# Four-layer GNN on one core: three units' row places per register load in layer 1, layer 2's end in groups, block counts in bf16

## The chip, the cores and the metric

One Trainium2 chip, of which the kernel uses one core. The metric is device time in microseconds (us) of one execution, the median of several runs; lower is better.

## The reference, cut to what matters

6250 nodes and 100000 edges sorted by destination, 128 features. Four pre-norm layers, each `x = x + layer(relu(layernorm(x)))`. Layer 0 sums neighbours' rows by destination and adds a small MLP. Layer 1 makes a message for every edge and sums them by source. Layer 2 is graph attention by source. Layer 3 is four-headed attention by destination.

```python
edge_index = jnp.stack([src, dst])
# layer 1, row = src, col = dst
edge_features = jnp.concatenate([h[row], h[col], edge_attr], axis=-1)
messages = softplus(edge_features @ W1 + b1) @ W2 + b2
aggregated = segment_sum(messages, row)
# layer 2
values = (g @ a_src)[src] + (g @ a_dst)[dst]          # g = h @ W
edge_e = exp(leaky(values) - max)
h_prime = segment_sum(edge_e * g[dst], src) / (segment_sum(edge_e, src) + 9e-15)
x = x + elu(h_prime)
```

## The kernel before, in words

Nodes lie in SBUF as 49 blocks of 128 (`X`, padded to `NB` = 52, 13 groups of four). Edges lie in 782 tiles of 128. A **pair** is one tile with one block that it touches; there are `PAIRS` = 830. Five pairs (`H`) are a **unit**; a segment sum is a one-hot matrix of 128x128 times the pair's 128 rows, added to the pair's block. The block and the tile of a pair are known only at run time, so an engine first loads five numbers from the table `regs` into registers and then addresses by them. `regs` has, in one row per use, block numbers at a stride of eight words and, from word `PLACES_AT` = 680, row places (the first row of a tile). Units of even and odd number take theirs from two rows of the table, 32 partitions apart.

Every engine has a program of its own, in order, and waits on semaphores. The order is written by hand; `repeat` (L79 to L90) runs a body once as straight code and then as a loop. The places that the change touches:

**The count of blocks** stands at the very start, after the first layer norm. 98 steps, each of eight tiles (`HB`): DVE compares the block of each of 8x128 sources with the numbers 0 to 48 (`block_rows`, L1465, a two-source comparison of 392 f32 elements per partition, written as bf16) and PE adds it up with a matmul against ones (`histogram`, L702). Two buffers `oh8` alternate: DVE waits in step n for PE's step n-2. Behind it on DVE stand a reduction (L1476), the clearing of the accumulator (L1491) and layer 0's segment sums, whose rows GpSimd (POOL) gathers ahead by indirect DMA into a ring of 20 (L548).

**Layer 1's second phase** (`messages1`, `message_rows`): 168 units, six (`V`) to a pass, in a ring of six buffers. Per unit SP loads five row places (`places_of`, L430), waits until the buffer is free (L434, L435), and issues five DMAs of 128 rows x 132 floats from `messages` (L437). Then DVE takes keys and payload from the rows (L1766, L1767), POOL makes five one-hots (L599), PE turns them (L891), ACT copies the turned ones out of PSUM (L1210, L1212), PE multiplies them with the node terms (L905), DVE adds (L1773, L1775), ACT does three passes of softplus (L1187 to L1189), DVE one more (L1780), PE sums up (L917), DVE adds to the accumulator (L1754). In a pass PE turns and multiplies the unit before and sums up the third one before. A place in the table is 4 x (680 + 5k) bytes from the row's start for the k-th unit of that row.

**Layer 2's end**: after the attention loop DVE divides the 52 blocks by their sums (L2016, all 128x6656 at once), takes the positive part (L2017) and the negative part (L2018), ACT takes exp of the negative part (L1302), DVE adds both and minus one (L2020) and adds that to `X` (L2021). Only then do layer 3's weights load and its statistics start.

**The table's filling** for the second phase stands in the projections of layer 1 (`source_numbers`, `source_places`, steps 3 and 4 of the dictionary `hidden`), between DVE's own work on a group.

The functions:

Of the kernel before, what the change touches and what calls it, by code (L numbers as in the profile page):

```python
# [15 lines left out]
BF16 = mybir.dt.bfloat16  # L16
I32 = mybir.dt.int32
# [18 lines left out]
H = 5  # L36
# [9 lines left out]
PLACES_AT = (UNITS // 2 + 1) * STRIDE  # L46
ITERS1 = UNITS // V
# [77 lines left out]
def gnn_kernel(nc, x, src, dst, edge_attr_128, L0_gnn_W1, L0_gnn_b1, L0_gnn_W2, L0_gnn_b2, L0_gnn_gamma,  # L125
               L0_gnn_beta, L1_gnn_W1, L1_gnn_b1, L1_gnn_W2, L1_gnn_b2, L1_gnn_U1, L1_gnn_ub1, L1_gnn_U2,
               L1_gnn_ub2, L1_gnn_gamma, L1_gnn_beta, L2_gnn_W, L2_gnn_attn, L3_gnn_weight, L3_gnn_att, out):
    with ExitStack() as ctx:
# [46 lines left out]
        regs = sb("regs", [P, PLACES_AT + UNITS // 2 * H], I32)  # L175
# [77 lines left out]
        hiT = s_shift[:, 0:W2]  # L253
        posT = payS_flat[:, 0:896]
# [170 lines left out]

        def message_rows(sp, i):

            for u in range(V):
                n = V * i + u
                _, places = nc.values_load_multi_w_load_instructions(  # L430
                    places_of(64, u % 2, V // 2 * i + u // 2), engines=[mybir.EngineType.SP], min_val=0, max_val=LASTBASE,
                    skip_runtime_bounds_check_because=IN_RANGE)
                if not first(i):
                    sp.wait_ge(s_seg1, n - V + 1)  # L434
                    sp.wait_ge(s_took, n - V + 1)  # L435
                for q in range(H):
                    sp.dma_start(ring1[u][:, q, :], messages[bass.ds(places[q], P), :]).then_inc(s_edge[u], 16)  # L437
# [635 lines left out]
        def _(act):  # L1073
# [227 lines left out]
            act.wait_ge(s_fin2, 2)  # L1301
            nc.scalar.activation(BT[:, :, :], BT[:, :, :], ACT.Exp).then_inc(s_fin2a, 1)  # L1302
# [40 lines left out]
        def _(dve):  # L1343
# [57 lines left out]

            def pairs(pe_count, order):

                for c in range(CH):
                    last = v.tensor_scalar(gbf[:, c, :], iota[:, :], rise[:, c:c + 1], None, ALU.is_gt)
                last.then_inc(s_ask0, 1)
                dve.wait_ge(s_pe0, pe_count)
                for half in range(2):
                    step(v.tensor_scalar(kpair[:, half * HP:half * HP + HP], PS[2 + half][:, 0:HP],
                                         float(TILES - 1), None, ALU.min))  # L1410
                step(v.tensor_tensor(bpair, iota[:, :], kpair, ALU.subtract))
                number_units(order)
                step(v.tensor_scalar(tmpp, kpair, float(P), float(LASTBASE), ALU.mult, ALU.min))
                place_units(order)
# [54 lines left out]
            def histogram(i):  # L1469
                for q in range(2):  # L1470
                    if not first(i):
                        dve.wait_ge(s_hist, 2 * i + q - 1)
                    block_rows(oh8[q], HB * (2 * i + q), HB)
            repeat(dve, STEPS // 2, histogram)
            dve.wait_ge(s_hist, STEPS)
            step(v.tensor_reduce(cnt_hi, PS[4][:, 0:HB * BLOCKS].rearrange("p (t h) -> p h t", h=BLOCKS), AX, ALU.add))  # L1476
# [182 lines left out]
            def source_numbers():  # L1659

                number_units(64, s_block)
                for row in (64, 96):
                    v.memset(regs[row:row + 1, STRIDE * ITERS:PLACES_AT], BLOCKS - 1)
                    v.memset(regs[row:row + 1, PLACES_AT + H * ITERS:], 0)

            def source_places():

                step(v.tensor_scalar(s_place, s_tile, float(P), float(LASTBASE), ALU.mult, ALU.min))
                place_units(64, s_place)
# [346 lines left out]
            step(v.tensor_tensor(BT[:, :, :], ACC[:, :, 0:D], spread(small[:, 6, :], NB), ALU.mult))  # L2016
            step(v.tensor_scalar(CT[:, :, :], BT[:, :, :], 0.0, None, ALU.max))  # L2017
            v.tensor_scalar(BT[:, :, :], BT[:, :, :], 0.0, None, ALU.min).then_inc(s_fin2, 1)  # L2018
            dve.wait_ge(s_fin2a, 2)
            step(v.scalar_tensor_tensor(CT[:, :, :], BT[:, :, :], -1.0, CT[:, :, :], ALU.add, ALU.add))  # L2020
            step(v.tensor_tensor(X[:, :, :], X[:, :, :], CT[:, :, :], ALU.add))  # L2021
# [190 lines left out]
```

## Time and profile before

| | |
|---|---|
| runs, median of 3 | 5110.95 us (5110.47 to 5111.21) |
| profiled execution | 5098.55 us |
| its span, first to last instruction | 5096.7 us |
| PE busy | 2899.9 us (57%) |
| DVE busy | 2994.6 us (59%) |
| ACT busy | 1407.7 us (28%) |
| POOL busy | 3514.3 us (69%) |
| layer 1's second phase, about | 2480 to 3140 us of the span |
| layer 2's end, about | 4430 to 4464 us |

No engine is busy throughout: the layers follow one another and each has its own bound. The chain of waits, followed back from the last instruction, is 37% POOL, 10% SP's queue, 9% DVE, 7% DMA, 6% PE, and 28% time in which an engine issues without a recorded wait. A share of the whole span therefore says little here; what a stage is bound by is read in a window of that stage.

### The profile page before, as it was taken

The page shows a single profiled execution, that of the slowest core. Times are in us where ns is not written, and L with a number is a line of the kernel's source. Part 1 is how long each engine was busy: PE and PEld are TensorE (multiplying, and loading weights), DVE is VectorE, ACT ScalarE, POOL GpSimd, SP SyncE. Part 2 cuts the span into 40 slices and gives each one's busy share as a digit, 9 for nine tenths or more (in the row PEclk, how much of TensorE's full clock was granted, in tenths as well). Part 3 has the DMA queues.
Part 4 walks back from the last instruction along what each step waited for, and adds up shares of the span by engine and source line. Part 5 has one row for each costly group of instructions (what it writes and reads, how often), then busy time and mean ns, then how long its engine had stood idle before and what let it go on. Part 6 is the DMA issues. An engine that isn't in the chain of part 4 may idle for free.

```text
span 5096.7 us, 89321 instructions
## 1 busy us (share of the span) xinstructions
PE 2899.9 (57%) x17877; PEld 2409.2 (47%) x17878; DVE 2994.6 (59%) x9051; ACT 1407.7 (28%) x3703; POOL 3514.3 (69%) x4308
## 2 busy tenths in 40 slices
PE   5755555553466666666688887545555555345540
PEld 1444444442366666566577776334444444334430
DVE  6775555557622222222477777666666666649995
ACT  1000000000322222222477775433333333331110
POOL 1677777773077777777788884067777777457763
PEclk7776666666788988988899999855555555558875
DMA  2111111110033333333333331021122212210001
GB/s 67 38 55 52 52 52 51 52 52 21 14 102 100 100 99 99 100 99 99 83 88 88 88 88 45 25 56 52 52 52 52 52 52 52 31 30 3 3 3 39
DMA packets 361938, 298.06 MB, mean 58 GB/s; under 512 B 82916, under 2 KB 320180, under 8 KB 361510
## 3 DMA queue, kind: packets, MB, share of 16 engines
q0 software_dynamic: 92960, 164.77, 11.8%
q1 hardware_dynamic: 264836, 131.56, 9.9%
q10 hardware_dynamic: 4098, 1.25, 0.1%
q8 instruction: 14, 0.23, 0.0%
q14 instruction: 30, 0.25, 0.0%
HBM read 230.88 MB, written 69.68 MB: 59 GB/s over the span
## 4 chain that ended last, share of the span: by engine, by line
POOL 37%; issue 28%; SPq 10%; DVE 9%; DMA 7%; PE 6%; POOLq 2%; ACT 2%; DVEq 1%; ACTq 0%
POOL mrow L548 11%; POOL rows L548 11%; SPq L437 6%; DMA messages<-mrow,pidx 6%; POOL messages L585 6%; POOL edge L652 5%; SPq L430 3%; POOL idxs L524 1%; PE PS L813 1%; POOL mrow L660 1%; POOL pidx L524 1%; DVE mrow L1438 1%; DVE CT L1465 1%; PE PS L709 1%; DVE mrow L1714 1%
## 5 line engine op out<-in xcount | busy, mean ns | idle before, releaser
L585 POOL DMA_INDIRECT messages<-mrow,pidx x830 | 816.0, 983 | 266.4 <-issue 181.4
L548 POOL DMA_INDIRECT rows<-table,idxs x840 | 805.6, 959 | 260.5 <-issue 204.1
L548 POOL DMA_INDIRECT mrow<-table,idxs x830 | 798.4, 962 | 229.4 <-issue 202.1
L836 PE MATMUL PS<-ident,onehot 128*128 128x128 f32 x830 | 235.4, 317 | 373.7 <-DVE onehot L1513 369.6
L1710 DVE TENSOR_SCALAR mrow<-pay 128x10 f32 (+1 forms) x166 | 27.3, 164 | 710.9 <-DMA messages<-mrow,pidx 710.9
L1505 DVE TENSOR_TENSOR ACC<-ACC,PS 128x129 f32 x830 | 239.8, 289 | 325.7 <-PE PS L739 230.4
L1513 DVE TENSOR_TENSOR onehot<-PS,dst_rel 128x640 f32<-128x640 f32 x474 | 386.9, 816 | 10.5
L652 POOL DMA_INDIRECT edge<-table,idxs x306 | 290.3, 949 | 86.5 <-issue 77.3
L836 PEld LDWEIGHTS PS<-ident,onehot 128*128 128x128 f32 x830 | 131.3, 158 | 403.4 <-DVE onehot L1513 198.2
L739 PE MATMUL PS<-rows,onehot 128*128 128x129 f32 x840 | 172.4, 376 | 232.7 <-DMA rows<-table,idxs 164.5
L1961 DVE SCALAR_TENSOR_TENSOR lnp<-iota,dst_rel,BT 128x128 f32<-128x128 f32 x845 | 294.7, 350 | 2.1 <-issue 1.2
L739 PE MATMUL PS<-mrow,onehot 128*128 128x129 f32 x820 | 164.4, 370 | 219.3 <-DMA mrow<-table,idxs 163.6
L905 PE MATMUL PS<-Hn,turned 128*128 x1680 | 232.3, 286 | 85.2 <-ACT turned L1210 69.5
L739 PEld LDWEIGHTS PS<-rows,onehot 128*128 128x128 f32 x840 | 152.2, 275 | 245.3 <-issue 234.4
L905 PEld LDWEIGHTS PS<-Hn,turned 128*128 128x128 f32 x1680 | 201.2, 192 | 124.6 <-issue 124.6
L1147 ACT ACTIVATE ACC<-ACC 128x6656 f32<-128x6656 f32 x1 | 5.8, 5762 | 908.0 <-DVE ACC L1591 908.0
L739 PEld LDWEIGHTS PS<-mrow,onehot 128*128 128x128 f32 x820 | 145.1, 269 | 231.8 <-issue 230.7
L879 PE MATMUL PS<-rows,onehot 128*128 128x130 f32 x840 | 211.4, 439 | 59.2 <-ACT rows L1294 37.0
L879 PE MATMUL PS<-mrow,onehot 128*128 128x130 f32 x840 | 211.4, 438 | 40.6 <-ACT mrow L1294 22.7
L837 PE MATMUL PS<-ident,edge 128*128 128x128 f32 x830 | 232.0, 311 | 0.0
L1200 ACT ACTIVATE turned<-PS 128x512 f32<-128x512 f32 (+1 forms) x249 | 113.1, 527 | 423.7 <-PE PS L837 417.7
L1200 ACT ACTIVATE rows<-PS 128x512 f32<-128x512 f32 (+1 forms) x249 | 113.1, 527 | 421.1 <-PE PS L837 406.6
(478 smaller groups left out, 8598.2 us busy)
## 6 DMA issues: line engine op xcount, KB each, us to landing
edge<-in_edge_attr_dram SPq DMA_DIRECT2D x830, 64.0 KB
rows<-messages SPq DMA_DIRECT2D x280, 66.0 KB
mrow<-messages SPq DMA_DIRECT2D x280, 66.0 KB, 1.8
pay<-messages SPq DMA_DIRECT2D x280, 66.0 KB, 1.8
rows<-table,idxs POOLq DMA_INDIRECT x840
mrow<-table,idxs POOLq DMA_INDIRECT x830, 2.5
messages<-mrow,pidx POOLq DMA_INDIRECT x830
edge<-table,idxs POOLq DMA_INDIRECT x306, 2.3
```

Source lines behind the costliest of these rows:

```text
L437: sp.dma_start(ring1[u][:, q, :], messages[bass.ds(places[q], P), :]).then_inc(s_edge[u], 16)
L548: nc.gpsimd.indirect_dma_start(rings[h // 2][:, j % R, 0:width], None, table[:, :], bass.IndirectOffsetOnAxis(idxs[:, j:j + 1], 0)).then_i ...
L585: nc.gpsimd.indirect_dma_start(messages[:, :], bass.IndirectOffsetOnAxis(pidx[:, j:j + 1], 0), mrow[:, j, :], None, bounds_check=E - 1, oo ...
L652: nc.gpsimd.indirect_dma_start(g8[:, j, :], None, table3[:, :], bass.IndirectOffsetOnAxis(idxs[:, j:j + 1], 0)).then_inc(s_row3[k], 16)
L739: last = nc.tensor.matmul(seg_ps(h, q), onehot[:, h * H + q, :], (rows, mrow)[r][:, h * H + q, 0:129], start=True, stop=True)
L836: nc.tensor.transpose(turn_ps(q)[:, 0:P], onehot[:, h * H + q, :], ident[:, :])
L837: last = nc.tensor.transpose(turn_ps(q)[:, P:2 * P], edge[:, h * H + q, :], ident[:, :])
L879: last = nc.tensor.matmul(seg_ps(h, q, 130), onehot[:, h * H + q, :], (rows, mrow)[u // 2][:, h * H + q, 0:130], start=True, stop=True)
L905: last = nc.tensor.matmul(own_ps(q), tw[:, (h * H + q) * P:(h * H + q + 1) * P], Hn[:, bass.ds(blocks[q], 1), :].rearrange("p a f -> p (a ...
L1505: last = v.tensor_tensor(to, to, seg_ps(h, q), ALU.add)
L1513: v.tensor_tensor(onehot[:, h * H:h * H + H, :], counts[:, 0:P].unsqueeze(1).to_broadcast([P, H, P]), keys.unsqueeze(2).to_broadcast([P, H ...
L1961: done(v.scalar_tensor_tensor(lnp[:, q, :], iota[:, 0:P], src_relS[:, bass.ds(H * n + q, 1)], BT[:, bass.ds(blocks[q], 1), :].rearrange("p ...
```

## The change

Three edits that do not touch one another.

1. Row places for layer 1's second phase are written in a new layout, 15 places (three units) in a slot of 16 words: units 0 to 2 of a pass in one row of the table, units 3 to 5 in the other. SP loads 15 registers at units 0 and 3 of each pass, where it loaded five at each unit. The DMAs and waits are the same.
2. Layer 2's end: the division goes by 13 groups of four blocks; ACT makes of each group `exp(min(x, 0))` with two passes (relu of -x, then exp of minus that); DVE adds the positive part to `X` in one pass over all blocks and then adds ACT's part minus one by groups.
3. The count of blocks: numbers and keys are copied to bf16 once (into `lnq` and `lnp`), the comparison has bf16 sources and a bf16 result, all with unit stride in the innermost dimension, and the order within a step is block-major instead of tile-major; the reduction reads it accordingly.

```diff
+TRIO = 3 * H
+TRIO_AT = 16
...
+        def trio_of(row, half, i):
+            row += 32 * half
+            return regs[row:row + 1, bass.ds(PLACES_AT + TRIO_AT * i, TRIO)]
...
             for u in range(V):
                 n = V * i + u
-                _, places = nc.values_load_multi_w_load_instructions(
-                    places_of(64, u % 2, V // 2 * i + u // 2), engines=[mybir.EngineType.SP], min_val=0, max_val=LASTBASE,
-                    skip_runtime_bounds_check_because=IN_RANGE)
+                if u % 3 == 0:
+                    _, places = nc.values_load_multi_w_load_instructions(
+                        trio_of(64, u // 3, i), engines=[mybir.EngineType.SP], min_val=0, max_val=LASTBASE,
+                        skip_runtime_bounds_check_because=IN_RANGE)
...
-                    sp.dma_start(ring1[u][:, q, :], messages[bass.ds(places[q], P), :]).then_inc(s_edge[u], 16)
+                    sp.dma_start(ring1[u][:, q, :], messages[bass.ds(places[H * (u % 3) + q], P), :]).then_inc(s_edge[u], 16)
...
-            act.wait_ge(s_fin2, 2)
-            nc.scalar.activation(BT[:, :, :], BT[:, :, :], ACT.Exp).then_inc(s_fin2a, 1)
+            def rise2(i):
+                act.wait_ge(s_fin2, 2 + i)
+                act.sem_inc(s_idleA, 1)
+                at = bass.ds(4 * i, 4)
+                step(nc.scalar.activation(CT[:, at, :], BT[:, at, :], ACT.Relu, scale=-1.0))
+                act.sem_inc(s_idleA, 1)
+                nc.scalar.activation(CT[:, at, :], CT[:, at, :], ACT.Exp, scale=-1.0).then_inc(s_fin2a, 1)
+            repeat(act, GROUPS, rise2, done)
...
-                    block_rows(oh8[q], HB * (2 * i + q), HB)
+                    v.tensor_tensor(oh8[q].rearrange("p t h -> p (t h)").rearrange("p (h t) -> p h t", t=HB), iotab,
+                                    hiTb[:, bass.ds(HB * (2 * i + q), HB)].unsqueeze(1).to_broadcast([P, BLOCKS, HB]),
+                                    ALU.is_equal).then_inc(s_oh8, 1)
+            v.tensor_copy(iotab, iota[:, 0:BLOCKS].unsqueeze(2).to_broadcast([P, BLOCKS, HB]))
+            step(v.tensor_copy(hiTb, hiT))
...
                 step(v.tensor_scalar(s_place, s_tile, float(P), float(LASTBASE), ALU.mult, ALU.min))
-                place_units(64, s_place)
+                place_trios(64, s_place)
...
-            step(v.tensor_tensor(BT[:, :, :], ACC[:, :, 0:D], spread(small[:, 6, :], NB), ALU.mult))
-            step(v.tensor_scalar(CT[:, :, :], BT[:, :, :], 0.0, None, ALU.max))
-            v.tensor_scalar(BT[:, :, :], BT[:, :, :], 0.0, None, ALU.min).then_inc(s_fin2, 1)
-            dve.wait_ge(s_fin2a, 2)
-            step(v.scalar_tensor_tensor(CT[:, :, :], BT[:, :, :], -1.0, CT[:, :, :], ALU.add, ALU.add))
-            step(v.tensor_tensor(X[:, :, :], X[:, :, :], CT[:, :, :], ALU.add))
+            def level2(i):
+                at = bass.ds(4 * i, 4)
+                v.tensor_tensor(BT[:, at, :], ACC[:, at, 0:D], spread(small[:, 6, at], 4), ALU.mult).then_inc(s_fin2, 1)
+            repeat(dve, GROUPS, level2)
+            dve.wait_ge(s_fin2, GROUPS + 1)
+            step(v.scalar_tensor_tensor(X[:, :, :], BT[:, :, :], 0.0, X[:, :, :], ALU.max, ALU.add))
+
+            def add2(i):
+                at = bass.ds(4 * i, 4)
+                dve.wait_ge(s_fin2a, 2 + i)
+                done(v.scalar_tensor_tensor(X[:, at, :], CT[:, at, :], -1.0, X[:, at, :], ALU.add, ALU.add))
+            repeat(dve, GROUPS, add2, done)
+            done.wait()
```

`place_trios` fills the new layout with four copies (two of 27 slots x 15 places, two of the rest), where `place_units` made two; one fill of zeros takes the place of two.

**SP's program in the loop of layer 1's second phase**, from the last DMA of a unit to the first of the next (here units 1 and 2 of a pass, even and odd buffers of the ring; ISA rows are register work). Before:

```order
L437 DMA rows<-messages 128x132
L430 ISA
L430 TENSOR_LOAD regs
L434 REGISTER_ALU
L437 ISA [waits s_took,s_seg1]
L437 DMA mrow<-messages 128x132
```

and now:

```order
L448 DMA rows<-messages 128x132
L445 REGISTER_ALU
L448 ISA [waits s_took,s_seg1]
L448 DMA mrow<-messages 128x132
L448 ISA
```

The register load and the address for it are gone between these units; they stand ahead of the waits of units 0 and 3 of a pass only.

**DVE's program at layer 2's end**, from the reciprocal of the sums to the flag for the weights of layer 3. Before:

```order
L2015 RECIPROCAL small<-small 128x52 [waits s_dve]
L2016 TENSOR_TENSOR BT<-ACC,small 128x6656 [waits s_dve]
L2017 TENSOR_SCALAR CT<-BT 128x6656 [waits s_dve]
L2018 TENSOR_SCALAR BT<-BT 128x6656 [waits s_dve]
L2020 SCALAR_TENSOR_TENSOR CT<-BT,CT 128x6656 [waits s_fin2a]
L2021 TENSOR_TENSOR X<-X,CT 128x6656 [waits s_dve]
```

and now (the rows of L92 are the loops):

```order
L2055 TENSOR_TENSOR BT<-ACC,small 128x512 [waits s_dve]
L92 UNCONDITIONAL_BRANCH
L92 ISA
L2055 ISA
L2055 TENSOR_TENSOR BT<-ACC,small 128x512
L92 REGISTER_ALU
L92 COMPARE_AND_BRANCH
L2058 SCALAR_TENSOR_TENSOR X<-BT,X 128x6656 [waits s_fin2]
L2063 SCALAR_TENSOR_TENSOR X<-CT,X 128x512 [waits s_fin2a,s_dve]
```

Two passes over all 52 blocks are gone from DVE and one wait for all of ACT's work has become a wait per group. No table load has come in on ACT between its two functions:

```order
L1311 ACTIVATE small<-small 128x52 [waits s_fin2]
L1317 ACTIVATE CT<-BT 128x512 [waits s_fin2]
L1319 ACTIVATE CT<-CT 128x512 [waits s_act]
L92 UNCONDITIONAL_BRANCH
L92 ISA
L1317 ISA [waits s_fin2]
L1317 ACTIVATE CT<-BT 128x512
L81 REGISTER_ALU
L1319 ACTIVATE CT<-CT 128x512 [waits s_act]
```

These are ACT's rows for the same place now; before there was one exp of 128x6656 after the small one.

## Rows read from the trace of the kernel before

**Rows 1.** The page: the chain's shares by engine; DMA issues, us to landing.
```profile
POOL 37%; issue 28%; SPq 10%; DVE 9%; DMA 7%; PE 6%; POOLq 2%; ACT 2%; DVEq 1%; ACTq 0%
...
mrow<-messages SPq DMA_DIRECT2D x280, 66.0 KB, 1.8
```
**Rows 2.** Phase's us, busy PE, PEld, DVE, ACT, POOL, PE clock, DMA share, GB/s.
```profile
2480.00:3140.00 660.00, 540.64 (x4200) 476.95 (x4200) 491.70 (x1681) 482.93 (x840) 578.40 (x840) 0.99 0.35 86
```
**Rows 3.** Chain of waits, 2695 to 2725 us, by line.
```profile
by line: SPq L437 53.2%; SPq L430 24.6%; issue 20.7%; SPq L434 0.7%; SPq L90 0.5%; SPq L435 0.4%
```
**Rows 4.** Chain pieces there: start us, us, what.
```profile
2709.84 1.07 SPq L430
...
2711.20 0.33 SPq L437
...
2711.72 0.33 SPq L437
...
2713.76 1.06 SPq L430
```
**Rows 5.** Register loads by line: duration ns min/median/max, first and last start.
```profile
L430 SPq TENSOR_LOAD <-regs x168: 517/1068/1091, 2475.1 to 3118.1; - x168
...
L472 SPq TENSOR_LOAD <-regs x830: 262/271/482, 302.2 to 2445.6; - x166
...
L897 PEldq TENSOR_LOAD <-regs x168: 577/582/764, 2483.5 to 3127.6; - x168
```
**Rows 6.** Chain pieces, 2660 to 2700 us: loads of three units in a row.
```profile
2690.92 0.52 SPq L430
...
2694.27 0.52 SPq L430
...
2697.78 1.07 SPq L430
```
**Rows 7.** PE in time: start us, us, line, out<-in, count [idle before].
```profile
2511.34 0.76 PE L891 MATMUL PS<-ident,onehot 128*128 128x128 f32 x5 [0.34 <-POOL onehot L599]
2512.60 1.38 PE L905 MATMUL PS<-Hn,turned 128*128 x10 [0.51 <-ACT turned L1210]
...
2525.58 0.71 PE L891 MATMUL PS<-ident,src_idx 128*128 128x128 f32 x5
```
**Rows 8.** Chain pieces in the count of blocks.
```profile
90.14 0.58 DVE CT L1465
...
90.76 0.52 PE PS L702
...
91.43 0.58 DVE CT L1465
```
**Rows 9.** DVE instructions by line: duration ns min/median/max, first and last start.
```profile
L1465 DVE TENSOR_TENSOR CT<-iota,s_shift x111: 559/567/660, 82.4 to 301.3; 128x392 bf16<-128x392 f32 x98, 128x490 bf16<-128x490 f32 x13
...
L1485 DVE TENSOR_SCALAR edge<-Hn x39: 416/427/661, 154.5 to 4532.8; 128x512 f32 x35, 128x512 f32<-128x512 f32 x4
...
L1889 DVE TENSOR_TENSOR BT<-BT,lnp x12: 682/684/692, 3226.6 to 3233.3; 128x512 f32 x11, 128x512 f32<-128x512 f32 x1
```
**Rows 10.** POOL in time: the first gather of layer 0 behind the full ring.
```profile
159.83 0.95 POOL L548 DMA_INDIRECT rows<-table,idxs  x1 [27.47 <-PE PS L739]
```
**Rows 11.** Chain pieces at layer 2's end.
```profile
4429.98 7.10 DVE BT L2016
...
4444.43 5.76 ACT BT L1302
4450.21 7.10 DVE CT L2020
4457.34 7.09 DVE X L2021
```
**Rows 12.** ACT instructions by line, as in Rows 9.
```profile
L1189 ACT ACTIVATE lnp<-lnp x97: 629/737/739, 2490.0 to 3219.9; 128x640 f32<-128x640 f32 x84, 128x512 f32<-128x512 f32 x13
```

**Rows 13.** One of the chain pieces in layer 1's projections, where the table is filled.
```profile
1334.01 2.86 PE PS L813 x8
```

More of the change, by code:

```diff
@@ L253, in gnn_kernel @@
         hiT = s_shift[:, 0:W2]
+        hiTb = lnp[:, :, :].rearrange("p a f -> p (a f)").bitcast(BF16)[:, 0:W2]
+        iotab = lnq[:, :, :].rearrange("p a f -> p (a f)").bitcast(BF16)[:, 0:HB * BLOCKS].rearrange(
+            "p (h t) -> p h t", t=HB)
         posT = payS_flat[:, 0:896]
@@ L1400, in place_units, with place_trios @@
                         "p (k q) -> p k q", q=H), by_unit(tmpp, row, parity)))
+            def place_trios(order, table):
+                whole = PAIRS // (2 * TRIO)
+                for half in range(2):
+                    row = order + 32 * half
+                    v.tensor_copy(regs[row:row + 1, PLACES_AT:PLACES_AT + TRIO_AT * whole].rearrange(
+                        "p (i q) -> p i q", q=TRIO_AT)[:, :, 0:TRIO],
+                        table[row:row + 1, 0:2 * TRIO * whole].rearrange(
+                            "p (i a q) -> p i a q", a=2, q=TRIO)[:, :, half, :])
+                    at = 2 * TRIO * whole + TRIO * half
+                    n = min(TRIO, PAIRS - at)
+                    step(v.tensor_copy(regs[row:row + 1, PLACES_AT + TRIO_AT * whole:PLACES_AT + TRIO_AT * whole + n],
+                                       table[row:row + 1, at:at + n]))
             def pairs(pe_count, order):
@@ L1472, in histogram @@
                         dve.wait_ge(s_hist, 2 * i + q - 1)
-                    block_rows(oh8[q], HB * (2 * i + q), HB)
+                    v.tensor_tensor(oh8[q].rearrange("p t h -> p (t h)").rearrange("p (h t) -> p h t", t=HB), iotab,
[3 more added lines that the diff above has]
+            step(v.tensor_copy(hiTb, hiT))
             repeat(dve, STEPS // 2, histogram)
             dve.wait_ge(s_hist, STEPS)
-            step(v.tensor_reduce(cnt_hi, PS[4][:, 0:HB * BLOCKS].rearrange("p (t h) -> p h t", h=BLOCKS), AX, ALU.add))
+            step(v.tensor_reduce(cnt_hi, PS[4][:, 0:HB * BLOCKS].rearrange("p (h t) -> p h t", t=HB), AX, ALU.add))
             step(v.memset(junk_hi, 1.0))
@@ L1663, in source_numbers @@
                     v.memset(regs[row:row + 1, STRIDE * ITERS:PLACES_AT], BLOCKS - 1)
-                    v.memset(regs[row:row + 1, PLACES_AT + H * ITERS:], 0)
+                v.memset(regs[96:97, PLACES_AT + TRIO_AT * (PAIRS // (2 * TRIO)) + PAIRS % TRIO:], 0)
             def source_places():
                 step(v.tensor_scalar(s_place, s_tile, float(P), float(LASTBASE), ALU.mult, ALU.min))
-                place_units(64, s_place)
+                place_trios(64, s_place)
             def source_first():
```

2 lines of the change are left out of this document (1 added, 1 removed).

## The prediction

> **What bounds the kernel now.** I read the chain of waits of the whole span first [rows 1]. It changes hands by layer, so the three edits must be judged each in its own stretch, and the chain inside that stretch says whether a microsecond there is a microsecond of the kernel.
>
> The big one is layer 1's second phase. Busy time by stretch [rows 2] shows POOL at 578 of 660 us and PE at 541, with nobody full. The chain inside it [rows 3] is almost all SP's queue: 53% issuing the five DMAs, 25% the register load L430, the rest SP's small work. The reader should see that SP waits for nobody there (L434 and L435, its waits, have 1%) and everybody waits for SP's rows. Its time per unit is read from two loads in a row: 3.92 us [rows 4], of which the load is 1.07 and the DMAs follow each other at 0.52. Over the phase 168 loads start between 2475.1 and 3118.1 us [rows 5], a mean pitch of 643.0 / 167 = 3.85 us. That SP sets the pace also shows where its load is short: after two loads of 0.52 the starts are 3.35 and 3.51 us apart [rows 6].
>
> In the count of blocks DVE and PE pass two buffers to and fro: one round of two steps takes 1.29 us [rows 8], and 98 steps are 49 rounds. What stands behind it is bound by DVE until POOL's gathers go on: POOL has filled its ring of 20 and then idles 27.5 us, until PE's first segment sum [rows 10]. So whatever the count loses, POOL's restart gains. Layer 2's end is a plain chain of DVE, DVE, DVE, ACT, DVE, DVE with nothing beside it [rows 11]: 34.5 us from 4429.98 to 4457.34 + 7.09.
>
> **Part 1, row places by three units.** Removed: in each trio three loads of five registers. These cost 0.52 or 1.07 us [rows 5, 6]. The short ones stand in pairs [rows 6], one pair in four; with the table's layout (5k words in each of two rows) they are k = 0, 4, 8..., where the address is a multiple of 16 bytes. So 42 of 168 are short, and the mean is (42 x 0.52 + 126 x 1.07) / 168 = 0.93. SP's other time per unit is 3.85 - 0.93 = 2.92. Added: one load of 15 registers at an aligned address, price L. A trio now takes SP 3 x 2.92 - 2 x 0.1 + L = 8.56 + L; the 0.1 is address work ahead of a load that goes with it (in [rows 4] the fifth DMA begins at 2711.20 + 4 x 0.52 = 2713.28 and takes 0.33, the load begins at 2713.76).
>
> L is not in the trace. Below: four words take no longer than one (a load of one register is 0.27, of five aligned 0.52 [rows 5, 6]: two steps of 0.26), so 15 words are four steps, 1.04 us. In proportion to the aligned load of five: 3 x 0.52 = 1.55 us. From the unaligned load, 1.07 / 5 = 0.214 per register: 3.21 us. From the single load, 0.271 x 15 = 4.07 us. PE's loads of five from slots of eight words, all aligned, take 0.58 every time [rows 5], no long ones among them; that is the nearest row to the new layout, and it says aligned slots are always cheap. I take 1.04 to 1.55. SP's pitch becomes (8.56 + 1.04) / 3 = 3.20 to 3.37 us.
>
> What is late next: PE. When rows are there early, its turn groups run from 2511.34 to 2525.58 in four pitches, 3.56 us each [rows 7]; in each PE waits 0.5 us for ACT's copy, a dependence that no earlier row shortens. POOL is busy 578.4 / 168 = 3.44 us per unit [rows 2]. So three engines stand at 3.2 to 3.56 and the new pitch is PE's, 3.56, as long as L is under 3 x 3.56 - 8.56 = 2.1 us. Gain: 167 x (3.85 - 3.56) = 48 us, less 2 us for loop entries that SP's pace does not set: **-46 us**. The ring doesn't break it: PE sums up unit n-6 in the same pass in which it turns unit n-4, so three passes, 10.7 us, lie from there to the turn of unit n; SP's issue of it takes 5 x 0.52 = 2.6, a landing 1.8 [rows 1], POOL's one-hots 3.4.
>
> Filling the table costs DVE two copies more, in a projection stage whose chain runs over PE's matmuls, 2.86 us in each group [rows 13]. I cost it at nothing; without that cover it would be one more copy of a row, 0.6 us.
>
> **Part 2, layer 2's end.** Old: 34.5 us [rows 11]. New, on DVE: 13 groups of 128x512 two-source. Twelve such instructions in a loop start between 3226.6 and 3233.3 [rows 9]: 0.61 apart. So 13 x 0.61 = 7.9 us, then one whole pass of the same kind as L2020, 7.1 us, then 13 more groups, 7.9 us, plus 0.3 for entries: 23.2. ACT: 0.63 us per pass of 128x512 [rows 12], two dependent ones and a loop about 1.25 per group, so it begins 0.7 after DVE and ends at 17.0 us, while DVE comes to its last group only at 7.9 + 7.1 + 12 x 0.61 = 22.3. For group 0 it is 15.0 against 2.0. ACT is hidden throughout; cover 5 us. **-11.3 us**. Bounds: if every group also cost 0.2 us for its loop, -6; nothing in it can fall under the 23.
>
> **Part 3, the count.** A round is DVE 0.58, PE 0.52 [rows 8] and two signals. The comparison gets 16-bit sources. No row here has a 16-bit two-source op. The nearest: at 512 f32 elements a one-source op takes 427 ns and a two-source op 684 [rows 9]; I take the difference, 257 ns, as what passing two elements at a time saves, so 392 elements would save 0.20. I take 0.20 x 48 = -9.7; the other bound is 0, if it stays at one at a time, which is what every two-source row of this trace does. PE needs 2 x 0.52 = 1.04 per round, just under the new 1.09, so it does not stop it. Added ahead: two copies to bf16 of 392 and 845 elements; by the one-source 427 ns for 512 [rows 9] about 0.4 and 0.7, with a wait 1.2 together, nothing beside them on DVE. **-8.5 us**, and +1.2 at the other bound.
>
> The rule for that: the Trainium skill, "VectorE: DVE Perf Modes", section on the perf-mode tier table, gives two-source ops a factor of two if all operands are 16-bit with unit stride, and none for f32. By that rule the sum is -8.5 and not +1.2. That two-source f32 ops are the slow kind, the trace agrees: 684 against 427 ns [rows 9]; no run here shows the 16-bit half.
>
> **Sum.** -46 - 11.3 - 8.5 = -65.8. The profiled execution took 5098.55 us, 12.4 less than the median of the runs; it would become 5032.8, and the median 5110.95 - 65.8 = 5045. A measurement of this kernel can tell about 0.2%, 10 us, from no change.
>
> **Rivals.**
> - **Each register has its price, as in the unaligned load.** L = 3.21 us, a trio 11.77, pitch 3.92: the phase is 12 us longer, the other edits bring 19.8: 5103. For: 1.07 / 5 fits most of the loads. Against: aligned ones cost 0.10 per register. The short loads of 0.52 speak against any fixed price per register. The Trainium skill, "Runtime: NRT & Kernel Launch", section on instruction fetch mechanics, has a rule of this kind: such a load costs about 200 ns per register "even for bulk" (it speaks of HBM, this table is in SBUF); as an estimate from that page L would be 3.0 us and the time 5093.
> - **Slower: every register costs as a load of its own.** L = 15 x 0.271 = 4.07, a trio 12.63, pitch 4.21: +60 us, net +40: 5151. It decides from L = 3.35 us, where the phase loses what the rest brings. SP then shows a load of 4 us in the chain at units 0 and 3. Against it: five cost 0.52 and not 1.36.
> - **The three near bounds get in each other's way.** PE, POOL and SP within 0.3 us of each other, coupled by a ring: the pitch stays at 3.68, the gain is 28: 5063. For: POOL's 3.44 and PE's 3.56 lie so close that a row that comes late delays both.
> - **The comparison does not get faster**: 5055.
>
> **How the numbers follow.** Forecast 62%, jostling 12%, no faster comparison 12%, per-register price 8%, slower 4%, other causes 2%, half on either side. The range takes in the first three cases, their unknown prices and a little: 5033 (all of part 1's 50 us, L small, comparison and groups better than taken) to 5082 (jostling together with a comparison that stays, and a group loop at its bound). Faster by over 0.2%: 62 + 12 + 12 + 1 = 87%; within: 8%; slower: 5%.
>
> **What would show it.** The register load of that phase 56 times at 1.0 to 1.6 us; the chain in the middle of the phase on PE and ACT instead of SP; turn groups 3.56 apart; the phase from first to last load about 596 us. POOL's stall before its second ring near 19 us instead of 27.5, comparisons at about 0.36 us. Layer 2's end in 23 us with no wait of DVE for ACT in the last loop. Wrong if the load is over 2.1 us, or if SP shows long waits and PE's pitch is still 3.7 or more. In the first case SP stays in the chain; in the second the step "PE's pitch is what remains" has failed.

## The result, and the profile after

The changed kernel takes 5029.4 us (median, 5020.5 to 5030.0), the kernel before 5110.7 beside it: a ratio of 0.9838, 95% interval 0.9821 to 0.9855, 81 us less. The forecast was 5045 with 5033 as its lower end, so the gain is 15 us larger than forecast and lies outside the range. The profiled executions, which are compared from here on, took 5098.55 and 5020.46 us: 78.1 less, where the sum of the prediction said 65.8. Both of them were shorter than the median of their kernel, by 12 and by 9 us.

The marks below are starts in the two traces, in us from the start of each span. The fourth column is the difference that has built up, the last what the stretch added to it.

| mark | before | after | after - before | stretch | forecast |
|---|---|---|---|---|---|
| first comparison of the count | 82.4 | 80.2 | -2.2 | -2.2 | +1.2 |
| first register load of layer 1's second phase (SP) | 2475.1 | 2462.5 | -12.6 | -10.4 | -9.7 |
| the two accumulators added (DVE) | 3139.0 | 3067.7 | -71.3 | -58.7 | -46 |
| layer 2's end, first pass | 4430.0 | 4362.7 | -67.3 | +4.0 | 0 |
| its last piece ends | 4464.4 | 4385.7 | -78.7 | -11.4 | -11.3 |
| end of the execution | 5098.55 | 5020.46 | -78.1 | +0.6 | 0 |

The first mark stands behind the two added copies (1.2 us), so the forecast of part 3, -8.5, is the sum of the first two rows. Without the copies the difference at the first mark is -3.3 us; the copies and the 98 comparisons together are worth -9.

**Layer 1's second phase.** The register loads by line (duration in ns, least, median and greatest, first and last start): SP's load of 15, and PE's load of five block numbers ahead of each product, which answers to L897 [rows 5].

```profile
L908 PEldq TENSOR_LOAD <-regs x168: 577/582/762, 2471.7 to 3055.7; - x168
...
L441 SPq TENSOR_LOAD <-regs x56: 1367/1375/1582, 2462.5 to 3038.0; - x56
```

SP's load is there 56 times at 1.375 us, inside the 1.04 to 1.55 that I took. PE's loads are 584.0 / 167 = 3.50 us apart where they were 644.1 / 167 = 3.86. The chain of waits from 2695 to 2725 us, by line and in its first pieces (start us, us, what), answers to [rows 3, 4]:

```profile
by line: PE PS L916 39.7%; PE PS L928 33.5%; ACT turned L1221 13.3%; PE PS L902 9.8%; issue 4.1%
```
```profile
2696.94 0.34 PE PS L902 x3
2697.28 0.02 issue
2697.30 0.50 ACT turned L1221
2697.80 0.13 issue
2697.93 1.38 PE PS L916 x10
2699.31 1.12 PE PS L928 x10
2700.43 0.34 PE PS L902 x3
```

SP has gone from the chain. What is left is one round per unit: PE turns three one-hots (L902, 0.34), ACT copies them out (L1221, 0.50, with 0.15 of signals), PE multiplies (L916, 1.38) and sums up (L928, 1.12). That is 3.49 us, from 2696.94 to 2700.43. PE in time, first in ScalarE's and VectorE's code that is written out for the first two passes of six units, then in the loop [rows 7]:

```profile
2507.48 0.71 PE L902 MATMUL PS<-ident,dst_rel 128*128 128x128 f32 x5
2508.70 1.38 PE L916 MATMUL PS<-Hn,turned 128*128 x10 [0.51 <-ACT turned L1221]
...
2511.03 0.71 PE L902 MATMUL PS<-ident,src_idx 128*128 128x128 f32 x5
```
```profile
2703.75 0.71 PE L902 MATMUL PS<-ident,onehot 128*128 128x128 f32 x5
2704.91 1.38 PE L916 MATMUL PS<-Hn,turned 128*128 x10 [0.45 <-ACT turned L1221]
...
2707.24 0.71 PE L902 MATMUL PS<-ident,onehot 128*128 128x128 f32 x5
```

The pitch is 3.55 in the first piece and 3.49 in the second, and the whole difference is in one number, PE's wait for the copy: 0.51 against 0.45. The pace of 3.56 that the prediction read [rows 7] carries the same 0.51: those four pitches lie in the written-out part too. The trace of before shows the shorter pitch as well, in the loop, where PE waits for nothing but the copy:

```profile
2700.23 0.71 PE L891 MATMUL PS<-ident,edge 128*128 128x128 f32 x5
2701.39 1.38 PE L905 MATMUL PS<-Hn,turned 128*128 x10 [0.45 <-ACT turned L1210]
...
2703.72 0.71 PE L891 MATMUL PS<-ident,edge 128*128 128x128 f32 x5
```

The busy times in a stretch of 50 us (columns as in [rows 2]) show how near the next engine is. POOL's 49.6 us say that it could be the bound as well as PE. Against it stands that PE waits for ACT alone there, in the second row (us in all, times, longest); an experiment has to confirm it.

```profile
2650.00:2700.00 50.00, 43.72 (x363) 40.46 (x362) 44.44 (x144) 41.22 (x72) 49.60 (x73) 1.00 0.43 97
```
```profile
PE PS L916 <- ACT turned L1221: 6.3, 14, 0.5
```

**The count of blocks.** The chain there, as in [rows 8], then the comparison by its line and POOL's stall, as in [rows 9, 10]:

```profile
89.97 0.37 DVE CT L1505
...
91.05 0.38 DVE CT L1505
```
```profile
L1505 DVE TENSOR_TENSOR CT<-lnq,lnp x98: 355/364/372, 80.2 to 132.7; 128x392 bf16<-128x392 bf16 x98
```
```profile
147.57 0.95 POOL L559 DMA_INDIRECT rows<-table,idxs  x1 [18.47 <-PE PS L750]
```

A round has gone from 1.29 to 1.08 us, all of it the comparison's 567 to 364 ns, and POOL's stall from 27.5 to 18.5. The two added copies (L1508, L1509) took 0.56 and 0.59 us.

**Layer 2's end**, DVE in time (start us, us, line), where before stood [rows 11], and ACT's first group:

```profile
4362.72 7.91 DVE L2055 TENSOR_TENSOR BT<-ACC,small 128x512 f32<-128x512 f32 x13
4370.67 7.09 DVE L2058 SCALAR_TENSOR_TENSOR X<-BT,X 128x6656 f32<-128x6656 f32 x1
4377.80 7.91 DVE L2063 SCALAR_TENSOR_TENSOR X<-CT,X 128x512 f32<-128x512 f32 x13
```
```profile
4363.53 0.63 ACT L1317 ACTIVATE CT<-BT 128x512 f32<-128x512 f32 x1 [1.65 <-DVE BT L2055]
...
4364.94 0.63 ACT L1317 ACTIVATE CT<-BT  x1
```

Three passes stand end to end, 22.99 us from 4362.72 to 4377.80 + 7.91, with no wait for ACT in the last, although ACT takes 1.40 us per group (4363.53 to 4364.94) and not 1.25.

**Two small shifts that no part of the change explains.** TensorE's clock was granted at other moments. Ahead of the count, where PE makes and sums masks, the windows (columns as in [rows 2], the clock third from the end, in parts of the full 2.4 GHz) read before:

```profile
55.00:60.00 5.00, 5.00 (x13) 2.57 (x12) 0.00 (x0) 0.00 (x0) 0.00 (x0) 0.81 0.00 0
```

and after:

```profile
55.00:60.00 5.00, 5.00 (x16) 2.73 (x15) 0.00 (x0) 0.00 (x0) 0.00 (x0) 1.00 0.00 0
```

The 3.3 us go with that clock and not with the change. The kernel with part 2 alone runs the code of before up to the count; its clock was 1.00 in that window, and its count began at 79.2 us. The kernel with part 1 alone had 0.63 there and began at 82.8. The changed kernel and the experiments with its code begin between 80.2 and 84.2, the late ones at a clock under 0.9. The other way about, behind the phase PE ran at 0.94 of full speed from 3090 to 3110 us and 0.83 from 3150 to 3170, where the same stages before had 1.00 and 0.91; layer 1's update and the norm behind it gave 2.6 of the 4.0 us back.

### The profile page after: what moved, and what is told of

It is laid out like the page before. It is cut to its first block, busy times and chain, and to the rows that moved or that the text cites. A ratio compares the mean times of both kernels' runs of the same rounds, so it can differ in the third digit from the quotient of the medians.

```text
span 5018.6 us, 89337 instructions
## 1 busy us (share of the span) xinstructions
PE 2865.2 (57%) x17877; PEld 2405.4 (48%) x17878; DVE 3008.0 (60%) x9076; ACT 1415.6 (28%) x3728; POOL 3517.4 (70%) x4308
## 3 DMA queue, kind: packets, MB, share of 16 engines
q10 hardware_dynamic: 4098, 1.25, 0.1%
## 4 chain that ended last, share of the span: by engine, by line
POOL 35%; issue 27%; PE 14%; DVE 10%; DMA 7%; ACT 3%; POOLq 2%; DVEq 1%; SPq 0%; ACTq 0%
POOL mrow L559 12%; POOL rows L559 11%; DMA messages<-mrow,pidx 6%; POOL messages L596 6%; PE PS L916 4%; PE PS L928 3%; POOL edge L663 2%; ACT turned L1221 2%; POOL idxs L535 1%; DVE CT L2144 1%; PE PS L902 1%; POOL mrow L671 1%; PE PS L824 1%; POOL pidx L535 1%; DVE mrow L1470 1%
## 5 line engine op out<-in xcount | busy, mean ns | idle before, releaser
L916 PE MATMUL PS<-Hn,turned 128*128 x1680 | 232.8, 286 | 77.9 <-ACT turned L1221 76.5
L916 PEld LDWEIGHTS PS<-Hn,turned 128*128 128x128 f32 x1680 | 201.6, 192 | 117.4 <-issue 117.4
```

What stands on the lines that cost most here:

```text
L916: last = nc.tensor.matmul(own_ps(q), tw[:, (h * H + q) * P:(h * H + q + 1) * P], Hn[:, bass.ds(blocks[q], 1), :].rearrange("p a f -> p (a ...
```

## The experiments

"A" and "B" in an expectation are the two theories that it sets against each other. The kernel before was run beside each group of experiments, and every ratio is to it; the changed kernel's is 0.984. The pitch is the mean distance between PE's turns (L902) over the 168 units of the phase.

**The three parts one by one.** Each takes the kernel before and makes one part of the change alone. The first:

```diff
-                _, places = nc.values_load_multi_w_load_instructions(
-                    places_of(64, u % 2, V // 2 * i + u // 2), engines=[mybir.EngineType.SP], min_val=0, max_val=LASTBASE,
+                if u % 3 == 0:
+                    _, places = nc.values_load_multi_w_load_instructions(
+                        trio_of(64, u // 3, i), engines=[mybir.EngineType.SP], min_val=0, max_val=LASTBASE,
```

with the table laid out for it.

> The kernel before with part 1 alone (15 places per load). Theory A, the phase has passed from SP to PE at 3.49 us a unit and nothing else changes: 58 to 60 us off the kernel before, ratio about 0.988, loads of 1.37 us, 56 of them. Rival B, the 12.6 us that the phase gained beyond the forecast came from the other two parts (an earlier start, another clock): then only 46 us off, and pitches of 3.56.

Measured: 5049.8 us, ratio 0.988 (0.9865 to 0.9895), 61 us less; pitch 3.496, load 1.371. So the whole of the surplus comes with part 1 alone, and a pitch of 3.56 is not what remains.

The second is layer 2's end by groups:

```diff
-            dve.wait_ge(s_fin2a, 2)
+                dve.wait_ge(s_fin2a, 2 + i)
+                done(v.scalar_tensor_tensor(X[:, at, :], CT[:, at, :], -1.0, X[:, at, :], ALU.add, ALU.add))
+            repeat(dve, GROUPS, add2, done)
```

> The kernel before with part 2 alone. Theory A: layer 2's end falls from 34.5 to 23.1 us, the whole by 11 us (0.2%), and no wait of DVE for ACT in the last loop. Rival B: ACT, which took 1.40 us a group, runs into DVE's last loop: 2 to 4 us less gain, seen as gaps between DVE's additions.

Measured: 5100.2 us, ratio 0.998 (0.9971 to 0.9989), 10.6 less; DVE's three passes take 23.0 us in its trace, end to end, as theory A has it. The third is the count on 16-bit copies:

```diff
+            step(v.tensor_copy(hiTb, hiT))
...
+                                    hiTb[:, bass.ds(HB * (2 * i + q), HB)].unsqueeze(1).to_broadcast([P, BLOCKS, HB]),
```

> The kernel before with part 3 alone. Theory A: the comparison takes 0.364 us instead of 0.567, the count itself 9 us less, and the 3.3 us that the changed kernel had gained even ahead of the count are the granted clock of that one execution: here the start of the count may lie anywhere between 79 and 83 us. Rival B: those 3.3 us belong to the change, and the count starts at 79 us here too, 12 us off in all.

Measured: 5102.1 us, ratio 0.9983 (0.9974 to 0.9992), 8.6 less and not 12, the comparison at 365 ns and the count from 80.7 us on: rival B is out. The three singles sum to 80.2 us against 81.3 for the whole: the parts do not touch each other.

**The table one word off.** All in the changed kernel; each slot of 15 starts 4 bytes behind a multiple of 16:

```diff
-            return regs[row:row + 1, bass.ds(PLACES_AT + TRIO_AT * i, TRIO)]
+            return regs[row:row + 1, bass.ds(PLACES_AT + 1 + TRIO_AT * i, TRIO)]
```

> The changed kernel with each slot of 15 places begun one word later, so that no load starts at a multiple of 16 bytes. Theory A, alignment sets the price as it did for five (1.07 against 0.52): a load of 15 takes about 3 us, a trio on SP 8.56 + 3 = 11.6, pitch 3.85, and the whole is 55 to 65 us slower than the changed kernel, about 5090. Rival B, one piece loses its alignment and the rest is moved in larger steps: a load of 1.6 to 2.0 us, still under the 2 us at which SP binds, and the time stays at 5030.

Measured: 5091.3 us, ratio 0.9963 (0.995 to 0.9976), 62 us slower than the changed kernel by the medians. Its loads by line, and its chain from 2650 to 2700 us:

```profile
L441 SPq TENSOR_LOAD <-regs x56: 3063/3073/3256, 2467.8 to 3104.6; - x56
```
```profile
by line: SPq L448 53.5%; SPq L441 24.8%; issue 19.8%; SPq L92 0.8%; SPq L445 0.8%; SPq L446 0.4%
```

The same 15 registers take 3.07 us instead of 1.375, and SP is the bound again at a pitch of 3.861. A loading of three units at once is thus worth nothing on the phase if the table is not aligned. The trio takes 3 x 3.861 = 11.58 us, which less its load leaves 8.51; the prediction had 8.56.

**Every load of 15 issued twice.** A second load ahead of the one that is used:

```diff
+                    nc.values_load_multi_w_load_instructions(
+                        trio_of(64, u // 3, i), engines=[mybir.EngineType.SP], min_val=0, max_val=LASTBASE,
...
                     _, places = nc.values_load_multi_w_load_instructions(
```

> The changed kernel with every load of 15 places issued twice in a row. Theory A, SP has a slack of about half a microsecond per trio over PE and no more: a trio on SP is 8.56 + 2 x 1.375 = 11.3 us, pitch 3.77, and the whole is 0.28 x 155 = 40 to 48 us slower than the changed kernel. Rival B, the ring of six gives more slack than the pitch says, and it costs under 20 us.

Measured: 5022.8 us, ratio 0.9847 (0.9832 to 0.9862), pitch 3.494: no cost. But the trace has 56 loads, not 112. The first load's registers are used by nobody and it never became an instruction, so the run says nothing about a load's price. A second version makes both loads count: the first unit of a trio takes its places from the first load, the other two from the second.

```diff
+                    _, early = nc.values_load_multi_w_load_instructions(
...
-                    sp.dma_start(ring1[u][:, q, :], messages[bass.ds(places[H * (u % 3) + q], P), :]
+                    sp.dma_start(ring1[u][:, q, :], messages[bass.ds((early if u % 3 == 0 else places)[H * (u % 3) + q], P), :]
```

> Each group of three units loads its 15 registers twice and uses both loads (the first unit takes its five from the first load, the other two from the second), so that SP issues 112 loads of 15 instead of 56; everything else is as in the changed kernel. Theory A: SP's time for a trio is 8.50 us plus its loads (11.58 us per trio measured with the table one word off, less its load of 3.07), so with two loads of 1.37 it is 11.25 us, a pitch of 3.75 instead of 3.49: 168 x 0.26 = some 43 us slower than the changed kernel, ratio to the kernel before about 0.992. Theory B: a load overlaps with the issue of the transfers ahead of it, so that its record is no cost of its own: within 10 us of the changed kernel, ratio 0.984 to 0.986.

Measured: 5071.4 us, ratio 0.9939 (0.9924 to 0.9954). The loads of one trio and the chain, 2650 to 2700 us:

```profile
2660.32 1.40 SPq L441
2661.76 1.38 SPq L444
```
```profile
by line: SPq L451 51.9%; issue 20.1%; SPq L441 14.0%; SPq L444 13.7%; SPq L448 0.8%; SPq L92 0.6%; SPq L449 0.4%
```

Pitch 3.768, so a trio of 11.30 where theory A said 11.25. SP's time for a trio is 8.5 us plus its loads, in both runs in which SP is the bound. By that sum it binds when the whole is over 3 x 3.49 = 10.5, a load of 2.0 us; the prediction had put this point at 2.1, and no run lies near it. With one aligned load the sum gives 3.29 us per unit, 0.2 to spare.

**ScalarE's code written out for six passes instead of two.** This tests where the 0.51 and the 0.45 above come from:

```diff
-            repeat(act, ITERS1, messages1, done, peel=2)
+            repeat(act, ITERS1, messages1, done, peel=6)
```

> The changed kernel with ACT's program for layer 1's second phase written out straight for six passes of six units instead of two, before its loop begins. Theory A, the pitch of 3.55 us in the first units of the phase belongs to ACT's straight code, where the copy of the turned one-hots starts 0.06 us later after PE than in the loop: PE's turn groups then come 3.55 apart up to about unit 36. Rival B, it belongs to the start of the phase: 3.49 from unit 13 on, as before.

Measured: 5024.3 us, one execution. The chain around the place where ScalarE enters its loop (ACTq is ScalarE's sequencer, where waits and register work run):

```profile
2598.93 0.34 PE PS L902 x3
2599.27 0.02 issue
2599.29 0.02 ACTq L1220
2599.31 0.04 issue
2599.35 0.50 ACT turned L1221
...
2602.48 0.34 PE PS L902 x3
2602.82 0.02 issue
2602.84 0.50 ACT turned L1221
...
2605.97 0.34 PE PS L902 x3
```

The pitch is 3.55 up to there (2598.93 to 2602.48) and 3.49 from there on (to 2605.97), although every other engine is long in its loop. Theory A holds: the 0.06 us belong to ScalarE's copy alone. The same rows show what they are. The copy needs two signals, `s_own`, which came long before, and `s_hot_turn` from PE's turn, which comes last. Written out, an instruction of its own (L1220) waits for the late one, `s_hot_turn`, and the copy carries the wait for `s_own`: PE's turn ends at 2599.27, L1220 runs at 2599.29, and the copy begins at 2599.35, 0.08 us behind the turn. In the loop it is the other way about: the separate instruction has waited for `s_own` long before, the copy itself waits for `s_hot_turn`, and it begins 0.02 us behind the turn (2602.82 to 2602.84). The first two units of the phase need no wait for `s_own`; their copies, also in written-out code, start as early as those of the loop. So it is not the written-out code as such but which instruction holds the late signal. No run swapped the two waits alone. The small change in total, 24 units x 0.06 = 1.4 us, is below what times can show; the trace shows it.

**Is it PE or POOL?** VectorE makes one of the five one-hots of a unit:

```diff
-                    for q in range(H):
+                    for q in range(H - 1):
...
+            def fifth(i, u):
+                v.tensor_scalar(hot1[u][:, H - 1, :], iota[:, 0:P], key[:, u * H + H - 1:u * H + H], None, ALU.is_equal
```

> VectorE makes the fifth one-hot of each unit instead of GpSimd, so GpSimd's time per unit falls from 3.45 to 3.50 us to some 2.4 to 2.8. Theory A: the pitch of 3.49 is TensorE's chain (turn, ScalarE's copy, product, sum), so taking a fifth of GpSimd's work away changes nothing: pitch 3.47 to 3.52, ratio to the kernel before 0.983 to 0.986; or a little slower, if VectorE's 0.2 to 0.3 us more delay its sums. Theory B: GpSimd, which in the changed kernel has no idle time between its groups, sets the pitch: it falls to 3.30 or less, by some 30 us or more, ratio 0.978 or lower.

Measured: 5025.9 us, ratio 0.9851 (0.9838 to 0.9865), pitch 3.491. Its window, 2650 to 2700 us:

```profile
2650.00:2700.00 50.00, 43.73 (x363) 40.46 (x362) 46.34 (x157) 41.12 (x72) 40.93 (x58) 1.00 0.42 95
```

POOL has gone from 49.6 to 40.9 us of 50, and PE's 43.7 has stayed. Theory A holds: 3.49 is the round of PE and ACT, and POOL's full row was not a bound. Why the row is so full, the changed kernel's trace shows by the durations of POOL's one-hots (ns, least, median and greatest):

```profile
L610 POOL TENSOR_SCALAR onehot<-iota,key x280: 590/597/1286, 2468.7 to 3041.1; 128x128 f32<-128x128 f32 x140
```

In 165 of the 168 units four one-hots take about 0.6 us and one about 1.2, and each of these 165 long ones lies over DVE's softplus of another unit (L1816, 0.82 us). That one of the two holds the other up is argued from this; no run moved the softplus away from them alone.

**Can the copy be taken off PE's path?** If PE sums up while ACT copies, 0.45 us of each round would go. Three orders tried it, each with and without the fifth one-hot on VectorE. First the order alone:

```diff
-                    for of, lag in ((turn_hot, 1), (add_own, 1), (sum_up1, 3)):
+                    for of, lag in ((turn_hot, 1), (sum_up1, 3), (add_own, 1)):
```

> The changed kernel with PE's order in a pass of layer 1's second phase changed: turn, sum up the third unit before, then the product with the node terms, so that PE has work while ACT copies. Theory A, PE's chain of turn, copy, product sets 3.49 us: PE loses its wait of 0.45 us and POOL's one-hots bind at 3.44 to 3.46, 5 to 8 us off the changed kernel. Rival B, the copies or DVE's additions come later and the ring turns slower: no gain or a loss.

Measured: 5160.3 us, ratio 1.0115 (1.0099 to 1.013), pitch 4.32: slower than the kernel before, as rival B has it. DVE and PE in time show the new round:

```profile
2656.67 0.69 DVE L1809 TENSOR_TENSOR pay<-pay,PS 128x512 f32<-128x512 f32 x1 [1.34 <-PE PS L916]
...
2657.47 0.91 DVE L1816 SCALAR_TENSOR_TENSOR pay<-pay,lnp 128x640 f32<-128x640 f32 x1
```
```profile
2658.52 1.38 PE L928 MATMUL PS<-pay,dst_rel 128*128 128x129 f32 x10 [1.34 <-DVE pay L1816]
```

DVE's softplus of unit n-3 (L1816) stands behind its addition for unit n-2 (L1809), which waits for PE's product; PE's sum waits for that softplus, and now the next product stands behind the sum. PE idles 1.34 us instead of 0.45. In the kernel's own order the same waits end under other work. The same with VectorE making the fifth one-hot:

> As the one with PE's new order, and DVE makes the fifth one-hot of each unit instead of POOL. Theory A, POOL falls to 2.75 us a unit and SP binds again at (8.56 + 1.375) / 3 = 3.31: 25 to 30 us off the changed kernel, about 5000. Rival B, DVE, busy about 3.0 us a unit already, becomes the bound with its waits: pitch 3.45 or more and no gain.

Measured: 5188.1 us, ratio 1.0171 (1.0157 to 1.0185), pitch 4.46. VectorE is in the round, so more work on it lengthens the round (4.46 against 4.32). Then the softplus ahead of the addition, alone and with the fifth one-hot:

```diff
-                    for of, lag in ((take_payload, 0), (add_pre, 2), (soft, 3), (add_up1, 4)):
+                    for of, lag in ((take_payload, 0), (soft, 3), (add_pre, 2), (add_up1, 4)):
```

> TensorE's order turn, sum up, product (which alone gave a pitch of 4.32) together with VectorE's softplus ahead of its addition of the own rows. Theory A: the slow pitch came from VectorE, whose softplus of one unit stood behind the addition for a later unit that waits for the product; with the softplus first TensorE never waits for it, ScalarE's copy hides under the sums, and the next bound is GpSimd at 3.45 to 3.50: ratio to the kernel before 0.982 to 0.986, with TensorE waiting for GpSimd (its turn 0.13 us behind GpSimd's last one-hot, as in the kernel before). Theory B: it is the place of the product that is slow, whatever VectorE does: pitch above 4, ratio 1.00 to 1.012.

> Both together: TensorE's order with the sums under ScalarE's copy, VectorE's softplus first, and VectorE making the fifth one-hot. Theory A: TensorE's chain is shortened and GpSimd relieved, and what binds next is VectorE at some 3.3 to 3.45 per unit or SP at 3.29: 7 to 33 us faster than the changed kernel, ratio 0.977 to 0.983. Theory B: VectorE is already so full (3.1 us of 3.5) that a fifth one-hot makes it the bound above 3.5: ratio above 0.984.

Measured: 5106.2 us, ratio 1.0008 (0.9999 to 1.0017), pitch 3.99; and 5159.2 us, ratio 1.0113 (1.0098 to 1.0129), pitch 4.30. Both theories A are out. The ratios lie in the ranges of both theories B, but the first of these, that it is slow whatever VectorE does, is not what the run shows: VectorE's order took the pitch from 4.32 to 3.99, so the first round is open. Another has closed, here in DVE's time:

```profile
2653.77 0.83 DVE L1816 SCALAR_TENSOR_TENSOR pay<-pay,lnq 128x640 f32<-128x640 f32 x1 [0.82 <-ACT lnq L1200]
...
2657.74 0.88 DVE L1816 SCALAR_TENSOR_TENSOR rows<-rows,lnp 128x640 f32<-128x640 f32 x1 [1.02 <-ACT lnp L1200]
```

Softplus, addition (at 2654.51), ACT's three functions of the sum just made (2655.42 to 2657.71), and the next softplus: 3.97 us from 2653.77 to 2657.74, in which DVE waits for ACT and ACT for DVE. A fifth one-hot on DVE lengthens that round too (3.99 to 4.30). Last, the sums and the softplus one unit later, so that neither round closes in one turn, again alone and with the fifth one-hot:

```diff
-                    for of, lag in ((turn_hot, 1), (sum_up1, 3), (add_own, 1)):
+                    for of, lag in ((turn_hot, 1), (sum_up1, 4), (add_own, 1)):
-                    for of, lag in ((take_payload, 0), (soft, 3), (add_pre, 2), (add_up1, 4)):
+                    for of, lag in ((take_payload, 0), (soft, 4), (add_pre, 2), (add_up1, 5)):
```

> TensorE's order turn, sum up, product, with the sums and the softplus one unit later (lag 4, accumulation lag 5) and the softplus ahead of the addition, so that neither the round VectorE - TensorE (pitch 4.32) nor the round VectorE - ScalarE (pitch 3.99) of the two earlier orders is closed within one turn. Theory A: the changed kernel's 3.49 is TensorE's chain of turn, copy, product and sum, 0.45 us of it idle under ScalarE's copy; with the sums under that copy the next bound is GpSimd at 3.40 to 3.50: pitch 3.40 to 3.50, TensorE's turn 0.13 us behind GpSimd's last one-hot, 0 to 15 us faster than the changed kernel (ratio to the kernel before 0.981 to 0.985). Theory B: the five engines and the ring of six units are so coupled that any later sum costs more than the copy's gap: pitch over 3.6, ratio over 0.989.

> The same with VectorE making the fifth one-hot, GpSimd thus off the bound. Theory A: the next bound is SP at 3.29 or VectorE at 3.3 to 3.45: 7 to 33 us faster than the changed kernel, ratio 0.977 to 0.983. Theory B: VectorE's extra work closes a new round through it: pitch over 3.6, ratio over 0.989.

Measured: 5068.2 us, ratio 0.9934 (0.992 to 0.9947), pitch 3.77; and 5067.8 us, ratio 0.9934 (0.9921 to 0.9948), pitch 3.74: theory B's numbers, both times. PE in time in the first:

```profile
2659.90 0.76 PE L902 MATMUL PS<-ident,onehot 128*128 128x128 f32 x5 [0.81 <-POOL onehot L610]
...
2662.79 0.76 PE L902 MATMUL PS<-ident,onehot 128*128 128x128 f32 x5
```

Here is what hiding the copy does: from 2659.90 to 2662.79 a turn takes 2.89 us, with no wait for ACT at all. So the copy's gap was on PE's path, as theory A has it. But the chain shows what it was traded for:

```profile
2656.53 1.39 PE PS L928 x10
2658.08 0.33 SPq L448
...
2664.35 1.84 DMA mrow<-messages
2666.73 0.74 DVE pay L1817
2667.51 1.40 PE PS L928 x10
```

A buffer of the ring of six comes free only at the sum. One unit later, the rows for it leave SP later, DVE waits for their landing at the head of its turn, and the softplus and the sum stand behind that wait. The round comes back after three units, 22.56 us for two of them (2656.53 to 2679.09), 3.76 per unit. Relieving POOL moves nothing there (3.74). A ring of more than six units might pay; it was not tried.

No version beat the changed kernel.

## Why the prediction was wrong

**The mechanism of part 1 was right, its size was not.** SP was the bound and left the chain; the load cost 1.375 us (taken 1.04 to 1.55); SP's other time for a trio is 8.51 to 8.55 (taken 8.56); PE's round with its wait for the copy is what remains. The step that failed is the term "the new pitch is PE's, 3.56", with "less 2 us for loop entries": -46 us, where the trace has -58.7. I read the four pitches between the turns of units 7 and 11 (counted from 0), in ScalarE's written-out first passes, and carried them over 167 pitches. 167 x 3.56 + 2 is 596.5 us; from the first turn to the last it took 584.4, 12.1 less. Of these the loop has 11.1: its 155 pitches are 3.49 on average, ScalarE's wait being 0.06 shorter there. The first twelve, entry of the loop included (one turn of 4.3), took 0.9 over twelve times 3.56, where I had set 2 aside: 1.1. The other 0.6 of the 12.7 is rounding and the two ends of the phase. I looked only where four pitches stood in a row, although the trace of before has the 3.49 inside its loop (2700.23 to 2703.72 above). 3.56 had no bound of its own in the range, and the range's lower end of 5033 gave part 1 four us more at most. Neither of the two signs of being wrong that I had named came, a load over 2.1 us or a pitch still at 3.7: I had asked only what could make the gain smaller.

**Part 3** was right: -8.5 forecast; -9 within the profiled pair, -8.6 alone. The comparison saved 203 ns for the 200 that I had taken from rows of another kind, f32 operations with one source and with two; that it came within 2% is in part luck. The rule of the Trainium skill, "VectorE: DVE Perf Modes", section on the perf-mode tier table, that two-source ops run at twice the rate with bf16 operands in SBUF, has the trace on its side in direction: 567 to 364 ns. The rival "the comparison does not get faster" is out.

**Part 2** was right: -11.3 forecast, -11.4 in the trace and -10.6 alone. ACT's 1.40 us per group instead of 1.25 ends its work at about 4381.8, under DVE's last loop, which ran to 4385.7.

**The rivals.** A price per register is shown for an address off the multiple of 16, 3.07 / 15 = 0.205 us, and not for an aligned one, 1.375 / 15 = 0.092. The Trainium skill, "Runtime: NRT & Kernel Launch", section on instruction fetch mechanics, gives about 200 ns per register, for loads from HBM; the run with the shifted table agrees with it and the changed kernel does not, so the measurement bounds that rule to unaligned reads here. (The recorded estimate from that page should read 5092 and not 5093: a load of 3.0 us makes a pitch of 3.853.) The slower rival, 4.07 us for a load, is out. The jostling rival has the opposite sign of what came: 154 pitches in a row at 3.49, from unit 13 to the last, none longer.

**The rest of the miss.** Of 78.1 - 65.8 = 12.3 us between the profiled executions the phase is 12.7, the earlier clock ahead of the count 3.3, the later clock behind the phase and small shifts -4.0, the others under 1 each way. The medians say 81.3; the 3 us more are within the spread of the runs (5020 to 5030), as the two profiled executions lay 12 and 9 us under their medians.

## What to carry to other kernels

When an edit moves the bound from one engine to the next, the new pace is the term that the whole gain hangs on: read it in the loop's steady state and at more than one place, and ask of each place whether it is written out or looped, since the two can put the waits on different instructions. Put tables of register values at multiples of 16 bytes; one word off undid three quarters of this change. And before reordering a round of engines, follow each wait to what stands behind it on its engine: three orders that shortened PE's own path cost some 50 to 140 us against the changed kernel, each by a round that had been open before.

## What the runs showed that I had not expected

- A load of 15 registers from SBUF takes 1.375 us at a multiple of 16 bytes and 3.073 one word behind it; of five 0.52 and 1.07 [rows 6].
- ScalarE starts a copy 0.06 us later behind PE's signal when an instruction of its own ahead of the copy waits for that signal than when the copy itself does (0.08 against 0.02 us behind the turn, PE's wait 0.51 against 0.45).
- POOL can be busy 49.6 us of 50 without setting the pace: with a fifth of its work gone its time fell to 40.9 and PE's pitch stayed at 3.49. In that row one one-hot in five takes 1.2 us instead of 0.6, each time over DVE's softplus. A chain of waits, not a busy row, tells the bound.
- The moment at which TensorE's clock rises ahead of the count differs between executions of the same code, and with it the start of the count: 79.2 to 82.8 us for the code of before, 80.2 to 84.2 for the changed one.
